# Gate and up products by Strassen's seven products over both token halves

## What was changed

The gate and up products are made once for both token halves. Each weight is cut in quarters (two halves of the hidden width by two of the model width), the transposed FFN input into four (model width by token half), and the four corners of the result come from seven products in place of eight (the Winograd form). Products 1 and 2 of the six hidden chunks come first and give one corner (half 0, chunks 0 to 5); ScalarE keeps product 1 of each. Then six blocks of ten products (6, 7, 5, 4, 3, each for gate and up) give the other three corners: ScalarE puts the kept product 1 back in a bank, product 6 is added on it, ScalarE copies the sum to another PSUM bank, and so on. The sums and differences of inputs are made by VectorE, those of weights by GpSimd. Each product has four matmuls. All down products come after the last block, from a second load of the down weights; those of half 1 run tile by tile. The checks of the gate and up weights move from ScalarE (a sum of squares) to VectorE (a largest value). The first load is cut in two, and its context half is copied by VectorE rather than ScalarE. Lines that serve only the branch not taken are left out.

```diff
...
+    HALF_PAIRS = [(0, 1), (2, 3), (4, 5)]
+    TURN_Z3_AFTER = ("p", 2, 2, 1)
+    STEPS = [(k, w) for k in (6, 7, 5, 4, 3) for w in range(2)]
+    half_pieces = [[("p", k, c, w) for k in (1, 2) for c in pair for w in range(2)] for pair in HALF_PAIRS]
...
+        def product_count(k, c, w):
+            return len(STEPS) * c + STEPS.index((k, w)) + 1
...
+        def quarter(w, row, col, c):
+            cols = slice((row * HB + c) * P, (row * HB + c + 1) * P)
+            return (ffn_gate, ffn_up)[w][:, 2 * col:2 * col + 2, cols]
...
+        def by_tile(a):
+            return a.rearrange("p (j n) -> p j n", j=TILES)
+        LOW, MID = (0, 1), (2, 3)
+        def half_tile(c, w):
+            return (bank[2 * c + w] if c < 2 else acc[2 * (c % 2) + w])[:, :]
...
-                sp.dma_start(pair(c), first_in[cols, :]).then_inc(wk_ctx_loaded[c], 16)
+                if c == 0:
+                    sp.dma_start(rows[:, 0, :], first_in[cols, 0:D]).then_inc(wk_ctx_loaded[c], 16)
+                    sp.dma_start(rows[:, 1, :], first_in[cols, D:2 * D]).then_inc(ctx_loaded, 16)
+                else:
+                    sp.dma_start(pair(c), first_in[cols, :]).then_inc(wk_ctx_loaded[c], 16)
...
                 load_gate_up(n)
+            pool.wait_ge(split_done, ready_count(("z", 2, TILES - 1)))
+            for i in range(DC):
+                pool.tensor_tensor(z0[:, i, :], z_hi[:, i, :].bitcast(f32), z_lo[:, i, :].bitcast(f32), ALU.add).then_inc(z0_ready, 1)
+            def weight_sums(c):
+                a11, a12, a21, a22 = ([quarter(w, row, col, c).bitcast(f32) for w in range(2)] for row in range(2) for col in range(2))
+                s1, s2, s3, s4 = ([weight_sum(k, c, w) for w in range(2)] for k in (1, 2, 3, 4))
+                if c >= 2:
+                    pool.wait_ge(product_done, len(STEPS) * (c - 1))
+                for w in range(2):
+                    pool.tensor_tensor(s1[w], a21[w], a22[w], ALU.add).then_inc(sums_ready, 1)
+                for w in range(2):
+                    pool.tensor_tensor(s3[w], a11[w], a21[w], ALU.subtract).then_inc(sums_ready, 1)
+                for w in range(2):
+                    pool.wait_ge(sums_ready, sums_count(1, c, w))
+                    pool.tensor_tensor(s2[w], s1[w].bitcast(f32), a11[w], ALU.subtract).then_inc(sums_ready, 1)
+                for w in range(2):
+                    pool.wait_ge(sums_ready, sums_count(2, c, w))
+                    pool.tensor_tensor(s4[w], a12[w], s2[w].bitcast(f32), ALU.subtract).then_inc(sums_ready, 1)
+            pool.wait_ge(down_checked, DOWN_LOADS)
+            for c in range(HB):
+                weight_sums(c)
+            pool.wait_ge(half_done, 2 * HB)
+            pool.wait_ge(sums_ready, sums_count(4, HB - 1, 1))
+            for n in range(AGAIN_LOADS):
+                pool.dma_start(gate_up[:, n // 2 * DC * H + n % 2 * AGAIN_C * D:n // 2 * DC * H + (n % 2 + 1) * AGAIN_C * D]
+                               .rearrange("p (c n) -> p c n", c=AGAIN_C),
...
                 nc.scalar.activation(wk_hi[:, c, :], rows[:, 2 * c, :], copy).then_inc(first_hi, 1)
-                nc.scalar.activation(ctx_hi[0][:, c, :], rows[:, 2 * c + 1, :], copy).then_inc(first_hi, 1)
+                if c:
+                    nc.scalar.activation(ctx_hi[0][:, c, :], rows[:, 2 * c + 1, :], copy).then_inc(first_hi, 1)
...
-            def check_weights(i):
-                n = gate_up_order[i]
-                act.wait_ge(gate_up_loaded[n], 16)
-                if i:
-                    act.wait_ge(weight_checked, i)
-                nc.scalar.activation(squares, gate_up_piece(n)[1].bitcast(f32), ACT.Square,
-                                     accum_out=weight_max[:, DOWN_LOADS + i:DOWN_LOADS + i + 1]).then_inc(weight_checked, 1)
...
+            def keep_first(c):
+                for w in range(2):
+                    act.wait_ge(first_product, 2 * c + w + 1)
+                    nc.scalar.activation(kept_first(w, c), half_tile(c, w), copy).then_inc(first_kept, 1)
+            def half_gate(c):
+                act.wait_ge(half_done, 2 * c + 1)
+                nc.scalar.activation(hidden(0, c), half_tile(c, 0), ACT.Silu, scale=DEQUANT).then_inc(half_silu, 1)
+            def turned_hi(count, dst, src):
+                act.wait_ge(turned_made, count)
+                for i in range(2):
+                    nc.scalar.activation(dst[:, i, :], src[:, i, :], copy).then_inc(turned_hi_done, 1)
+            def bring_first(c):
+                for w in range(2):
+                    if c:
+                        act.wait_ge(corner_done, corner_count(7, c - 1, w))
+                    nc.scalar.activation(bank[w], kept_first(w, c), copy).then_inc(first_back, 1)
+            def hidden_hi(b, c):
+                if b == 0:
+                    act.wait_ge(*((half_full, c + 1) if c < HB else (corner_full, 3 * (c - HB) + 2)))
+                else:
+                    act.wait_ge(corner_full, 3 * (c % HB) + (3 if c < HB else 1))
+                nc.scalar.activation(hid_hi(b, c), hidden(b, c), copy).then_inc(hid_hi_done[b], 1)
+            attended(1, 0)
+            attended(1, 1)
+            act.wait_ge(down_checked, DOWN_LOADS)
+            act.wait_ge(first_product, 1)
+            nc.scalar.activation(kept_first(0, 0), half_tile(0, 0), copy).then_inc(first_kept, 1)
+            attended(1, 2)
+            act.wait_ge(first_product, 2)
+            nc.scalar.activation(kept_first(1, 0), half_tile(0, 1), copy).then_inc(first_kept, 1)
+            attended(1, 3)
+            keep_first(1)
+            square_root(3)
+            half_gate(0)
+            half_gate(1)
+            keep_first(2)
+            keep_first(3)
+            half_gate(2)
+            half_gate(3)
+            act.wait_ge(turned_made, 4)
+            for i in range(2):
+                nc.scalar.activation(by_tile(b22_hi[:, i, :]), z1[:, 2 + i], copy).then_inc(turned_hi_done, 1)
+            turned_hi(4, t2_hi, t2)
+            keep_first(4)
+            keep_first(5)
+            turned_hi(6, t3_hi, t3)
+            act.wait_ge(turned_split, 2)
+            bring_first(0)
+            turned_hi(6, t1_hi, t1)
+            half_gate(4)
+            half_gate(5)
+            turned_hi(8, t4_hi, t4)
+            act.wait_ge(half_done, 2 * HB)
+            act.wait_ge(z0_ready, DC)
+            for c in range(HB):
+                for w in range(2):
+                    act.wait_ge(product_done, product_count(6, c, w))
+                    if c:
+                        act.wait_ge(corner_done, corner_count(4, c - 1, w))
+                    else:
+                        act.wait_ge(half_full if w else half_silu, HB - 1)
+                    nc.scalar.activation(acc[LOW[w]][:, :], bank[w], copy).then_inc(low_kept, 1)
+                hidden_hi(0, c)
+                if c:
+                    hidden_hi(0, c - 1 + HB)
+                for w in range(2):
+                    act.wait_ge(product_done, product_count(5, c, w))
+                    if c:
+                        act.wait_ge(corner_full if w else corner_silu, 3 * c)
+                    else:
+                        act.wait_ge(half_full if w else half_silu, HB)
+                    nc.scalar.activation(acc[MID[w]][:, :], bank[w], copy).then_inc(mid_kept, 1)
+                act.wait_ge(corner_done, corner_count(7, c, 0))
+                nc.scalar.activation(hidden(1, HB + c), hidden(1, HB + c), ACT.Silu, scale=DEQUANT).then_inc(corner_silu, 1)
+                if c < HB - 1:
+                    bring_first(c + 1)
+                act.wait_ge(corner_done, corner_count(4, c, 0))
+                nc.scalar.activation(hidden(0, HB + c), hidden(0, HB + c), ACT.Silu, scale=DEQUANT).then_inc(corner_silu, 1)
+                act.wait_ge(product_done, product_count(3, c, 0))
+                nc.scalar.activation(hidden(1, c), acc[MID[0]][:, :], ACT.Silu, scale=DEQUANT).then_inc(corner_silu, 1)
+            hidden_hi(0, HC - 1)
+            act.wait_ge(product_done, len(STEPS) * HB)
+            for c in range(HC):
+                hidden_hi(1, c)
...
+            def check_gate_up(i):
+                dve.wait_ge(gate_up_loaded[gate_up_order[i]], 16)
+                nc.vector.tensor_reduce(weight_max[:, DOWN_LOADS + i:DOWN_LOADS + i + 1], gate_up_piece(gate_up_order[i])[1].bitcast(f32),
+                                        AX.X, ALU.max, apply_absolute_value=True).then_inc(weight_checked, 1)
...
@@ -616,20 +791,21 @@
                 normalise(1, j)
             for e in range(DC):
                 query(0, e)
+                check_gate_up(e)
             check_down(0)
...
             def attention(masked):
                 for j in range(TILES):
                     z_part(1, j)
+                for i in range(DC, 2 * DC - 1):
+                    check_gate_up(i)
                 if masked:
                     mask_pieces(0)
                 residual(0)
                 norm_scale(2)
```

(242 more changed lines are left out.)

236 lines of the change are left out of this document (116 added, 120 removed).

## The program it belongs to

```
x = x + tanh(g_xattn) * attn(layernorm(x), ctx, ctx, mask)
x = x + tanh(g_ffn) * ffn(layernorm(x))
attn: qp, kp, vp = relu(q Wq + bq), relu(k Wk + bk), relu(v Wv + bv)
      relu((relu(qp kp^T) / sqrt(512) + mask) vp)
ffn:  h = silu(x Wg^T / 127) * (x Wu^T / 127);  h Wd^T / 127
```

## Baseline

| | before |
|---|---|
| median of 3 runs | 264.26 us (263.2 to 264.49) |
| the profiled execution | 263.97 us, span of its slowest core 262.2 us |
| spans of the eight cores | 258.7 to 262.2 us, granted TensorE clock 0.999 to 1.000 |
| TensorE busy | 251.8 us (96%), 1124 matmuls and transposes |
| VectorE busy | 122.1 us (47%) |
| ScalarE busy | 102.9 us (39%) |
| GpSimd busy | 14.4 us (5%) |
| chain that ended last | 96% TensorE, 2% DMA |

### Profiler output for the unedited kernel

How to read it: one execution, slowest core, us unless ns; L and a number is a source line. 1 busy time by engine, 2 the same in 40 slices (tenths; PEclk the granted TensorE clock), 3 DMA queues, 4 the chain that set the end, 5 groups by cost and what they waited for, 6 DMA issues and landing times.

```text
span 262.2 us, 2893 instructions; the slowest of 8 cores (258.7 to 262.2 us)
## 1 busy us (share of the span) xinstructions
PE 251.8 (96%) x1124; PEld 207.2 (79%) x1124; DVE 122.1 (47%) x207; ACT 102.9 (39%) x163; POOL 14.4 (5%) x21
## 2 busy tenths in 40 slices
PE   1899999999999999999999999999999999999995
PEld 0688888888888788888788888888888888888883
DVE  1755695667955360882555433322237222232334
ACT  2754354742256949552545133212122121221320
POOL 0118002114000000000000000000000000000000
PEclk9999999999999999999999999999999999999999
DMA  6999956978990000000000000000004000000004
GB/s 159 294 384 316 346 194 250 256 218 248 305 327 4 6 1 0 0 2 4 5 2 0 0 0 4 0 0 0 2 0 160 0 2 0 0 0 0 2 0 160
DMA packets 8198, 23.95 MB, mean 91 GB/s; under 512 B 736, under 2 KB 992, under 8 KB 8176
## 3 DMA queue, kind: packets, MB, share of 16 engines
q1 hardware_dynamic: 5264, 13.63, 16.2%
q0 software_dynamic: 2912, 10.03, 12.2%
HBM read 21.56 MB, written 2.10 MB: 90 GB/s over the span
## 4 chain that ended last, share of the span: by engine, by line
PE 96%; DMA 2%; ACT 0%; issue 0%; DVE 0%; DVEq 0%
PE bank L869 33%; PE acc L882 8%; PE acc L883 8%; PE acc L717 6%; PE acc L719 6%; PE acc L718 6%; PE bank L719 6%; PE bank L718 6%; PE bank L717 6%; PE bank L765 3%; DMA rows<-first_in_dram 2%; PE bank L810 2%; PE bank L814 2%; PE bank L813 2%; PE acc L810 2%; PE acc L813 1%
## 5 line engine op out<-in xcount | busy, mean ns | idle before, releaser
L683 DVE TENSOR_TENSOR staged<-bank,staged 128x512 f32<-128x512 f32 x24 | 16.6, 691 | 64.2 <-PE bank L869 61.8
L869 PE MATMUL bank<-turned,gate_up 128*128 128x512 f32 x192 | 45.4, 390 | 0.4 <-issue 0.4
L869 PE MATMUL bank<-shared,gate_up 128*128 128x512 f32 x192 | 45.1, 389 | 0.0
L869 PEld LDWEIGHTS bank<-turned,gate_up 128*128 128x128 f32 x192 | 36.0, 188 | 8.3 <-issue 0.8
L869 PEld LDWEIGHTS bank<-shared,gate_up 128*128 128x128 f32 x192 | 36.0, 188 | 7.5
L882 PE MATMUL acc<-ffn_down,value_hidden 128*128 128x512 f32 x96 | 37.8, 393 | 0.0
L883 PE MATMUL acc<-ffn_down,value_hidden 128*128 128x512 f32 x96 | 37.4, 390 | 0.0
L476 ACT ACTIVATE value_hidden<-staged 128x512 fp32r<-128x512 f32 x24 | 15.2, 632 | 46.6 <-DVE staged L683 46.6
L471 ACT ACTIVATE staged<-bank 128x512 f32<-128x512 f32 x24 | 14.4, 598 | 42.2 <-PE bank L869 42.2
L685 DVE TENSOR_TENSOR value_hidden<-staged,value_hidden 128x512 fp32r<-128x512 f32 x24 | 16.6, 693 | 19.5 <-ACT value_hidden L476 19.5
L883 PEld LDWEIGHTS acc<-ffn_down,value_hidden 128*128 128x128 f32 x96 | 18.0, 188 | 3.6
(11 more groups left out here) (91 smaller groups left out, 364.9 us busy)
## 6 DMA issues: line engine op xcount, KB each, us to landing
mask_rows<-mask_t_dram SPq DMA_DIRECT2D x4, 1024.0 KB, 12.4
gate_up<-wu_t_dram POOLq DMA_DIRECT2D x4, 768.0 KB, 11.7
ffn_down<-wd_t_dram POOLq DMA_DIRECT2D x3, 1024.0 KB, 7.9
gate_up<-wg_t_dram POOLq DMA_DIRECT2D x4, 768.0 KB, 11.1
rows<-first_in_dram SPq DMA_DIRECT2D x4, 512.0 KB, 7.8
rows<-second_in_dram SPq DMA_DIRECT2D x4, 512.0 KB, 7.6
rows<-x_dram SPq DMA_DIRECT2D x8, 256.0 KB, 12.9
out_dram<-rows SPq DMA_DIRECT2D x7, 256.0 KB, 2.1
```

The lines of the kernel that those rows point to most:

```text
L683: nc.vector.tensor_tensor(s, bank[place["u", b, c] % BANKS][:, :], s, ALU.mult).then_inc(hid_full, 1)
L869: last = mm(dst[:, :], left, right, start=(i == 0 and not large), stop=(i == len(terms) - 1))
```

## Forecast, written ahead of the run

TensorE, busy 96% of the span, was taken to set the time. Terms: 264.3 - 11.3 - 0.5 + 4 + 1.5 + 0.5 = 258.5 us, range 254 to 264.

## On the chip

Faster: a run takes 3.7% less time than it did.

The changed kernel takes 253.6 us (median of 4 runs), the kernel before 263.26 us (median of 5 runs, the three of the table above among them): ratio 0.9628, 95% interval 0.961 to 0.9646, faster.

What follows compares the result with a forecast made beforehand.

Steps and rivals of the forecast that it cites:

- This term: Gate and up products: 48 of 384 matmuls removed, each worth 0.236 us of TensorE, 11.3 us less.
- The step that failed: Middle blocks: VectorE falls behind beside GpSimd's weight sums, TensorE waits about 0.7 us a block, some 4 us more.
- The wait before block 0: Ahead of block 0: 14 VectorE operations (9.7 us) against 10 products (9.4 us), about 1.5 us of TensorE wait.
- The flag: Weight checks moved to VectorE, 1.7 us each, push the flag past the end of the queries, about 0.5 us more.
- The start: Split first load and a copy moved from ScalarE to VectorE may start TensorE some 0.5 us earlier.
- the strongest rival: Six blocks: GpSimd's sums double most VectorE operations, losing 13 us, about 266 us; slower by over 0.5% given 0.09.

Runs made afterwards that it cites:

- the first three experiments: Each on the changed kernel: first load in one piece again, 255.07 us; product 7 made twice, 264.45 us; no weight sums beside the blocks, 253.43 us.

## Review

### Why the prediction missed: the right cause, with waits in the blocks that never came

The kernel went from 263.26 to 253.6 us; forecast were 258.5 us, with a range of 254 to 264. Faster was right, the gain was 9.7 us where 5.8 had been forecast, and the time lies just below the range.

**The main cause.** TensorE sets the time, and gate and up need 48 matmuls fewer, 336 in place of 384. Each is worth its distance to the next, 0.2267 us, together 10.9 us. With product 7 of each block made twice, so that the 48 matmuls were back and nothing else was undone, the kernel took 264.45 us, 10.85 us more. This term was forecast as 11.3 us, because 45.4 us of busy time over 192 counts each group's overlapping end too; the starts in a timeline give the truer 0.2267.

**The step that failed: "I expect VectorE to fall behind in the middle blocks and TensorE to wait about 0.7 us a block, some 4 us in all".** TensorE's wait in the blocks was 0. The forecast had seen a subtraction with both inputs in SBUF take 1.5 us in place of 0.69 beside GpSimd, and made 0.7 us a block of it without counting how many of a block's eleven VectorE operations would pay that price. In the blocks only operations with both inputs in SBUF grew (0.68 to 1.22 or 1.26 us), and from the third block on only two of the four of that kind ran while GpSimd worked; the seven with an input in PSUM stayed at 0.69. Besides, VectorE's operations overlap at their ends as matmuls do: back to back one starts every 0.60 us, so eleven took 7.1 us where 7.6 had been reckoned. A block thus held at most 8.0 us of VectorE work against TensorE's 9.1. With GpSimd's block sums left out it held 7.1 us, and the kernel took 253.43 us: the contention there cost the kernel nothing that the runs can resolve. This is by what the Trainium skill states in "SBUF — State Buffer", section "Who interferes with whom": a VectorE instruction with at most one SBUF input outside the 2-port modes does not contend with GpSimd. The trace agrees: 0.69 us with GpSimd busy, 0.69 us without.

**The wait before block 0, forecast at 1.5 us, did not stand there, but 2.2 us of waits arose earlier.** The forecast's own figures, 9.7 us of VectorE against 9.4 of TensorE, differ by 0.3 us only, and nothing in it gives the other 1.2. The path it meant, from the turned tiles through VectorE's sums, did hold TensorE up, through ScalarE and one step earlier: at the fifth hidden chunk TensorE waited 1.0 us for the kept copy of product 1, which stands on ScalarE behind the high parts of two turned inputs, for which ScalarE itself had waited 2.24 us. This is read from the timeline and was not tried by a run; with the transposes 1.5 us earlier (GpSimd's weight sums held back) the wait was still 0.98 us, as it must be if it hangs on the turned tiles. The other 1.2 us stood at the transposes, and the forecast did not have them. They were GpSimd's: the four normalisations ahead of them took 6.53 us beside it, and 1.92 us when its weight sums were held back, with the wait gone on all eight cores. The same section of the Trainium skill ("SBUF — State Buffer", "Who interferes with whom") says that `tensor_scalar` can enter a 2-port mode and can then contend with GpSimd; the normalisation is a TENSOR_SCALAR, and the 6.53 us agree.

**The flag, forecast at 0.5 us, cost nothing.** The weight checks on VectorE took 1.74 us each, as forecast, but the flag's value was ready at 109.0 us and TensorE asked for it at 110.9.

**The start, forecast at 0.5 us, was worth about 1.5.** The forecast did not say what the split of the first load would do to the latest core. TensorE's first wait was 4.4 to 4.7 us on three cores before and 3.3 us at the most after. The metric is the slowest core, so the late cores count in full. With one load and the copy back on ScalarE the kernel took 255.07 us, with first waits of 4.2 to 4.8 us on three cores.

Taken together: forecast were -11.3 - 0.5 + 4 + 1.5 + 0.5 = -5.8 us. The parts measured are -10.9 - 1.5 + 2.7 = -9.7 (the 2.2 us of waits cost 2.7 us at the pace of the matmuls), and the difference of the medians is -9.7; each part is known to some tenths only, so the close fit is in part luck. That GpSimd's sums would make the kernel slower (266 us) was the strongest rival; six blocks in which TensorE never waited rule it out.

### What to carry to other kernels

Before a price of contention is put on an engine, sort its operations by kind and by where their inputs lie, and count only those that both take the price (here both inputs in SBUF, and the SBUF-to-SBUF normalisation) and run at the same time as the other engine. Here the helpers filled 67 to 88% of a block paced by TensorE and the removed matmuls came back in full; a block laid out in the order of the program, with each operation at its distance to the next, would have shown that room. An engine works in the order of its program: a short copy that TensorE needs should not stand behind copies that wait for a third engine (read from this trace, not tried). For a metric of the slowest core look at the first wait of every core, not of one, and compare a stage on all cores before a gain is called lost.

### What the runs showed of the hardware beyond what was expected

- A 128x512 normalisation (TENSOR_SCALAR, SBUF to SBUF) went from 0.48 to 1.63 us beside GpSimd, 3.4 times, while GpSimd's 128x256 sums kept their 0.71 us. Beside the SBUF subtractions of the blocks both sides lost: VectorE 0.68 to 1.22 us, GpSimd 0.71 to 0.94 us.
- Which side loses is not fixed. The same four normalisations beside the same sums took 6.0 to 6.6 us on 30 of the 32 cores of four profiled executions (this change and the first three experiments), but 3.3 and 3.5 us on the other two, with GpSimd slowed to 0.90 us and no wait at the transposes; when the sums were held back, the two SBUF differences took 3.45 us on three cores and 1.95 us on five.
- Product sums restarted by ScalarE's write to a PSUM bank, with TensorE adding onto them, cost TensorE nothing: six blocks of 40 matmuls ran at 0.2267 us each without a gap.
- With the first load cut in two of 256 KB (and its second half's copy on VectorE) in place of one of 512 KB, the first wait ran from 1.8 to 3.8 us over four profiled executions, in place of 2.4 to 4.8 us over two.
